# Linear attention of layer 1 in channel rows and 32x32 blocks, with the keys brought to token order by a VectorE turn and transfers within SBUF

### What is the reference?

```python
x = x + L1(_gn(x))

def L1(x, w_qkv, w_out, b_out, ln_scale):
    n = h * w                                     # 4096 tokens
    qkv = jnp.einsum('bhwc,cf->bhwf', x, w_qkv)
    q, k, v = jnp.split(qkv, 3, axis=-1)          # each (b, n, 4 heads, 32)
    q = jax.nn.softmax(q, axis=-1) * (1.0 / np.sqrt(DIM_HEAD))
    k = jax.nn.softmax(k, axis=1)                 # over the tokens
    v = v * (1.0 / n)
    context = jnp.einsum('bnhd,bnhe->bhde', k, v)
    out = jnp.einsum('bhde,bnhd->bnhe', context, q)
    out = jnp.einsum('bhwd,dc->bhwc', out, w_out) + b_out
    mu = jnp.mean(out, axis=-1, keepdims=True)
    var = jnp.mean(jnp.square(out - mu), axis=-1, keepdims=True)
    return (out - mu) * jax.lax.rsqrt(var + LN_EPS) * ln_scale
```

### Which lines change?

`linear` keeps an image in 32x32 blocks (partition: token within a group of 32, within its channel group; column: group of 32 tokens, channel of 32), and a VectorE transpose of 32x32 blocks, `turn`, takes it to channel rows and back. The input is loaded twice: in blocks by four transfers whose runs are 32 channels (`image_of`), and by tokens, as before. Queries and keys are computed by channels; the values are not computed, but the sum over tokens of input times keys is, and is multiplied by the values' weights afterwards. The exponentials of the keys are turned and then moved within SBUF by 16 transfers. Input biases enter at the evacuation or in the output's bias column, and the output's mean is taken out of the weights beforehand. The output is turned to blocks, squared and summed, normalised, and stored by four transfers with runs of 32 channels. The lines removed from the three engines' functions are those of the listing above and are left out of the diff below, as are the new semaphores.

```diff
         l_tok, l_chan, l_k_c = tiles_at(0), area[:, N:2 * N], area[:, 2 * N:3 * N]
-        qv = area[:, 3 * N:5 * N].rearrange("p (t f c) -> p t f c", f=2, c=C)
-        k_t, fin = tiles_at(5 * N), tiles_at(6 * N)
+        x_blk, q_c, k_t, fin = area[:, 3 * N:4 * N], area[:, 4 * N:5 * N], tiles_at(5 * N), area[:, 6 * N:7 * N]
+        k_b, q_t, o_c, o_b = fin, l_chan, l_k_c, area[:, 5 * N:6 * N]
         w_s = wp_all[:, 0:3 * C].rearrange("p (f c) -> p f c", f=3)
         lw_s = wn_s[:, :].rearrange("p (f c) -> p f c", f=3)
-        wo_s, ls_s, bl_s = wq_s[:, 0:C], wq_s[:, C:2 * C], wq_s[:, 2 * C:3 * C]
+        wo_s, bl_s, hm_s = wq_s[:, 0:C], wq_s[:, C:2 * C], wq_s[:, 2 * C:3 * C]
+        ls_s = wp_all[:, 3 * C:3 * C + HC]
+        bcol = st.sb("bcol", [P, 4])
...
+        mix, l_gt, lve, lrt, lsc, lsum = (late[:, i * P:(i + 1) * P] for i in range(6))
...
-        lj = [("x", g, 3 + g // 3) for g in range(NG)] + [("k", g, 10 + g // 4) for g in range(NG)]
-        lj += [("qv", g, 12 + g // 3) for g in range(2 * NG)]
-        lj += [("kt", g, 17 + g // 3) for g in range(NG)]
-        lj += sorted([("qt", g, 25 + g // 3) for g in range(NG)] + [("o", g, 28 + g // 2) for g in range(NG)], key=lambda j: j[2])
+        lj = [("k", g, 6 + (g + 1) // 3) for g in range(NG)] + [("q", g, 9 + g // 2) for g in range(NG)]
+        lj += [("o", g, 30 + g // 4) for g in range(NG)]
         LJ = len(lj)
-        FIRST = {kind: min(n for n, j in enumerate(lj) if j[0] == kind) for kind, _, _ in lj}
+        LOADS, STORES = 18 * 16, 4 * 16
+
+        def image_of(dram, b, g):
+            return dram[b, :, :].rearrange("(j s) c -> s j c", s=HC)[:, :, HC * g:HC * g + HC]
+
+        def evacuated(b, kind):
+            return b * LJ + after(lj, kind)
...
+                        for g in range(GROUPS):
+                            sp.dma_start(x_blk[HC * g:HC * g + HC, :].rearrange("p (j d) -> p j d", d=HC), image_of(mid, b, g)).then_inc(l_x, 16)
+                        sp.dma_start(w_s, A["l1_w_qkv"].rearrange("c (f d) -> c f d", d=C)).then_inc(l_x, 16)
+                        sp.dma_start(wo_s, A["l1_w_out"]).then_inc(l_x, 16)
+                        sp.dma_start(bl_s, A["l1_b_out"].broadcast_to([P, C])).then_inc(l_x, 16)
+                        sp.dma_start(bcol[:, 2:3], A["l1_b_out"].rearrange("o (c u) -> (o c) u", u=1)).then_inc(l_x, 16)
+                        for g in range(GROUPS):
+                            r = slice(HC * g, HC * g + HC)
+                            sp.dma_start(ls_s[r, :], bcast(A["l1_ln_scale"][r], HC)).then_inc(l_x, 16)
+                            sp.dma_start(hm_s[r, :].rearrange("p (o d) -> p o d", d=HC),
+                                         A["ident"][0:HC, 0:HC].unsqueeze(1).broadcast_to([HC, GROUPS, HC])).then_inc(l_x, 16)
                         for r in (slice(0, P // 2), slice(P // 2, P)):
                             sp.dma_start(l_tok[r, :, :], batch(mid, b)[r, :, :]).then_inc(l_x, 16)
-                        sp.dma_start(w_s, A["l1_w_qkv"].rearrange("c (f d) -> c f d", d=C)).then_inc(l_x, 16)
-                        sp.dma_start(wo_s, A["l1_w_out"]).then_inc(l_x, 16)
-                        sp.dma_start(ls_s, bcast(A["l1_ln_scale"], P)).then_inc(l_x, 16)
-                        sp.dma_start(bl_s, A["l1_b_out"].broadcast_to([P, C])).then_inc(l_x, 16)
+                    if slot == 14:
+                        sp.wait_ge(l_kb, b + 1)
+                        for h in range(GROUPS):
+                            kept = k_b[HC * h:HC * h + HC, :].rearrange("p (i u d) -> p i u d", u=GROUPS, d=HC)
+                            for u in range(GROUPS):
+                                sp.dma_start(k_t[HC * u:HC * u + HC, :, HC * h:HC * h + HC], kept[:, :, u, :]).then_inc(l_kt, 16)
                     if b + 2 < BATCH and slot < 3:
                         keep(b + 2, slot + 1)
                     if slot == LG - 1:
                         sp.wait_ge(l_fin, b + 1)
-                        for r in (slice(0, P // 2), slice(P // 2, P)):
-                            sp.dma_start(batch(out, b)[r, :, :], fin[r, :, :]).then_inc(l_out, 16)
+                        for g in range(GROUPS):
+                            sp.dma_start(image_of(out, b, g), fin[HC * g:HC * g + HC, :].rearrange("p (j d) -> p j d", d=HC)).then_inc(l_out, 16)
                     yield
...
+                    if slot == 3:
                         pe.wait_ge(l_stat, b + 1)
                         pe.matmul(ps_s[:, 0:2], gm_s[:, :], m2[:, :], start=True, stop=True).then_inc(l_gsum, 1)
...
+                    if slot == 6:
                         pe.wait_ge(l_nm, b + 1)
...
+                        pe.matmul(ps_s[:, 2:3], w_s[:, 0, :], sc[:, 3:4], start=True, stop=True)
+                        pe.matmul(ps_s[:, 3:4], w_s[:, 2, :], sc[:, 3:4], start=True, stop=True).then_inc(l_bias, 1)
+                    if slot == 8:
+                        pe.wait_ge(l_norm, b * 2 + 2)
+                        pe.matmul(ps_c[:, 3 * P:3 * P + 1], wo_s, bcol[:, 1:2], start=True, stop=True).then_inc(l_bl, 1)
                     for n, (kind, g, own) in enumerate(lj):
                         if own != slot:
                             continue
                         bank = ps[n % NB]
...
                         if n >= NB:
                             pe.wait_ge(l_act, b * LJ + n - NB + 1)
...
                         if kind == "k":
                             if g == 0:
...
+                                pe.wait_ge(l_norm, b * 2 + 1)
                             last = pe.matmul(bank[:, :], lw_s[:, 1, :], l_chan[:, g * 512:g * 512 + 512], start=True, stop=True)
...
+                        if kind == "q":
+                            last = pe.matmul(bank[:, :], lw_s[:, 0, :], l_chan[:, g * 512:g * 512 + 512], start=True, stop=True)
                         if kind == "o":
                             if g == 0:
                                 pe.wait_ge(l_mixc, b + 1)
...
+                            last = pe.matmul(bank[:, :], mix, q_c[:, g * 512:g * 512 + 512], start=True, stop=True)
                         last.then_inc(l_job, 1)
+                    if 17 <= slot < 25:
+                        if slot == 17:
+                            pe.wait_ge(l_kt, (b + 1) * GROUPS * GROUPS * 16)
+                        for t in range(NT // 8 * (slot - 17), NT // 8 * (slot - 16)):
+                            mm = pe.matmul(ps_c[:, 0:P], l_tok[:, t, :], k_t[:, t, :], start=t == 0, stop=t == NT - 1)
+                        if slot == 24:
+                            mm.then_inc(l_ctx, 1)
+                    if slot == 26:
+                        pe.wait_ge(l_gtc, b + 1)
+                        pe.matmul(ps_c[:, P:2 * P], lw_s[:, 2, :], l_gt, start=True, stop=True).then_inc(l_cv, 1)
+                    if slot == 28:
+                        pe.wait_ge(l_blk, b + 1)
+                        pe.matmul(ps_c[:, 2 * P:3 * P], blocks[:, :], wo_s, start=True, stop=True).then_inc(l_mix, 1)
+                    if slot == 34:
+                        pe.wait_ge(l_sq, b + 1)
+                        pe.matmul(vsum, hm_s, lsum, start=True, stop=True).then_inc(l_vs, 1)
                     yield
...
+                        bank, at = ps[n % NB][:, :], slice(g * 512, g * 512 + 512)
                         if kind == "k":
+                            ins = act.activation(l_k_c[:, at], bank, ACT.Copy)
+                        if kind == "q":
                             if g == 0:
                                 act.wait_ge(l_norm, b * 2 + 2)
...
+                            ins = act.activation(q_c[:, at], bank, ACT.Identity, bias=bcol[:, 0:1])
+                        if kind == "o":
+                            ins = act.activation(o_c[:, at], bank, ACT.Identity, bias=bcol[:, 2:3])
                         ins.then_inc(l_act, 1)
...
+                def turn(dst, src):
+                    return dve.transpose(dst.rearrange("p (j d) -> p j d", d=HC), src.rearrange("p (j d) -> p j d", d=HC))
+
+                q = q_t.rearrange("p (j d) -> p j d", d=HC)
+                per = [P, P, HC]
                 for slot in range(LG):
+                    if slot == 3:
+                        dve.wait_ge(l_x, b * LOADS + LOADS)
+                        step_l(turn(l_chan, x_blk))
+                        moments(l_chan, step_l, l_x, b * LOADS + LOADS, 0, l_stat)
+                    if slot == 5:
+                        variance(step_l, l_gsum, l_var, b)
+                    if slot == 6:
+                        scaling(step_l, l_std, l_nm, b)
+                        dve.tensor_scalar(lw_s[:, :, :], w_s[:, :, :], sc[:, 2:3], None, ALU.mult).then_inc(l_norm, 1)
                     if slot == 7:
...
+                        step_l(dve.tensor_reduce(kmax[:, :], wo_s, AX, ALU.add))
+                        step_l(dve.tensor_scalar(kmax[:, :], kmax[:, :], 1.0 / C, None, ALU.mult))
```

(126 more changed lines are left out.)

75 lines of the change are left out of this document (1 added, 74 removed).

### What does the profiler show before the change?

How to read it: one execution, slowest core, us unless ns; L and a number is a source line. 1 busy time by engine, 2 the same in 40 slices (tenths; PEclk the granted TensorE clock), 3 DMA queues, 4 the chain that set the end, 5 groups by cost and what they waited for, 6 DMA issues and landing times. The chain is left out here.

```text
span 8873.7 us, 105149 instructions
## 1 busy us (share of the span) xinstructions
PE 2830.9 (32%) x40912; PEld 2118.6 (24%) x40912; DVE 5744.7 (65%) x6519; ACT 1435.2 (16%) x3359; POOL 4464.1 (50%) x4748
## 2 busy tenths in 40 slices
PE   2012000110011101110011001102554776999997
PEld 1000000000001100000011000102333665888884
DVE  7578776878656576878566665655744764555553
ACT  1000000000001000000010001002221333444442
POOL 0777777777777777777777777770000000000000
PEclk6555555555555555555555555556777888999998
DMA  4444355444633343434633343331226233222225
GB/s 82 130 118 121 108 139 142 118 121 114 165 111 112 111 127 111 122 117 119 160 112 111 110 130 111 112 109 44 42 87 171 69 93 81 66 66 67 66 65 189
DMA packets 820688, 965.84 MB, mean 109 GB/s; under 512 B 281796, under 2 KB 641336, under 8 KB 815672
## 3 DMA queue, kind: packets, MB, share of 16 engines
q0 software_dynamic: 221184, 604.27, 23.1%
q1 hardware_dynamic: 571656, 320.70, 14.8%
q10 hardware_dynamic: 27440, 34.87, 1.1%
HBM read 797.09 MB, written 155.99 MB: 107 GB/s over the span
## 5 line engine op out<-in xcount | busy, mean ns | idle before, releaser
L520 POOL DMA_INDIRECT l_rec<-records,l_row x4608 | 4407.9, 957 | 1609.3 <-issue 1402.8
L1065 DVE TENSOR_TENSOR l_rec<-l_rec,l_psv 128x4608 f32<-128x4608 f32 x128 | 634.1, 4954 | 1611.3 <-DMA l_rec<-records,l_row 1611.2
L666 PE MATMUL l_pso<-l_wo,l_att_c 128*128 128x128 f32 x256 | 101.8, 501 | 4493.0 <-DVE l_att_t L1083 4483.6
L666 PEld LDWEIGHTS l_pso<-l_wo,l_att_c 128*128 128x128 f32 x256 | 64.1, 311 | 4557.9 <-DVE l_att_t L1083 4548.1
L2339 DVE COPY l3p_mix<-l3p_ps 128x512 f32<-128x512 f32 x1024 | 660.0, 686 | 581.8 <-PE l3p_ps L2215 581.8
L1083 DVE TENSOR_REDUCE l_att_t<-l_rec 128x128 f32<-128x4608 f32 x128 | 1004.4, 7847 | 4.4
L767 ACT ACTIVATE l_prob<-l_score,l_low 128x9 f32<-128x9 f32 x512 | 148.0, 291 | 5287.6 <-DVE l_low L1069 5287.6
L2301 ACT ACTIVATE l3p_mix<-l3p_ps 128x512 f32<-128x512 f32 x1024 | 556.6, 596 | 669.2 <-PE l3p_ps L2215 669.2
L1066 DVE TENSOR_REDUCE l_psv<-l_rec 128x144 f32<-128x4608 f32 x128 | 635.0, 4961 | 4.4
L1081 DVE TENSOR_TENSOR l_rec<-l_rec,l_psv 128x4608 f32<-128x4608 f32 x128 | 634.0, 4953 | 4.5
L2176 POOL COPY l3p_four<-l3p_fil 128x128 f32 (+1 forms) x64 | 18.7, 292 | 1201.2 <-PE l3p_psm L2268 1200.3
(11 more groups left out here) (355 smaller groups left out, 5384.2 us busy)
## 6 DMA issues: line engine op xcount, KB each, us to landing
l_rec<-records,l_row POOLq DMA_INDIRECT x4608, 2.7
l2b_w<-l_w SPq DMA_DIRECT2D x32, 1024.0 KB, 10.7
records<-l_area SPq DMA_DIRECT2D x48, 512.0 KB, 9.9
l_row<-meta SPq DMA_DIRECT2D x124, 154.0 KB, 2.4
l_x_hat<-l3a_xout ACTq DMA_DIRECT2D x32, 512.0 KB, 4.8
l3p_xin<-l_x_hat SPq DMA_DIRECT2D x128, 128.0 KB, 3.2
l_y_raw<-l3p_yr SPq DMA_DIRECT2D x64, 256.0 KB, 3.4
l3p_yin<-l_y_raw SPq DMA_DIRECT2D x128, 128.0 KB, 2.9
```

The costliest lines, as they stand in the source:

```text
L520: pool.indirect_dma_start(out=rec[:, r, c % HT, :], out_offset=None, in_=records[b].rearrange("r c d -> r (c d)"), in_offset=bass.Indirect ...
L666: pe.matmul(ps_p, att_c[:, :], wo0_s[:, :], start=True, stop=True).then_inc(s_proj, 1)
L1065: step(dve.tensor_tensor(keys, keys, asked.broadcast_to([P, GROUPS, TAPS * CORNERS, HC]), ALU.mult))
```

### How fast was the old version?

| | |
|---|---|
| Time, median of 3 runs | 8,879.96 us (8,873.57 to 8,881.27) |
| The profiled execution's own time | 8,875.48 us |
| Its span | 8,873.7 us, 105,149 instructions |
| TensorE matmul busy | 2,830.9 us (32%) |
| VectorE busy | 5,744.7 us (65%) |
| ScalarE busy | 1,435.2 us (16%) |
| GpSimd busy | 4,464.1 us (50%) |
| DMA packets | 820,688, of which 281,796 under 512 B |
| Mean granted TensorE clock | 0.649 |

### What was predicted before the run?

The prediction took GpSimd's gathers to bound the first 6,020 us, with only batch 3 exposed after them. It summed 8,880 + 23 (load) + 13 (store) + 20 (scattered runs) + 6 (row loads) = 8,942 us, range 8,900 to 9,015.

### What happened to the run time?

About level: a run takes 0.35% more time than it did.

The changed kernel takes 8,910.11 us (median of 9 runs, 8,903.74 to 8,918.30) against 8,879.96 us before: 30 us or 0.35% slower, ratio 1.0035 with a 95% interval of 1.0025 to 1.0046. Repeated in another session beside the kernel before, unaltered, it gave the same ratio, 1.0035 (1.0020 to 1.0049).

What follows compares the result with a forecast made beforehand.

Steps and rivals of the forecast that it cites:

- a case to which the prediction gave 0.11: The whole kernel's time stays within 0.2% of the kernel before; chance 0.11.
- Gathers of the first 6,020 us, stretched issues: In the first 6,020 us, bound by gathers, the linear attention of three batches lies in slack; no cost was added for stretched issues.
- Row loads held back in the queue: Beside the gathers, the changed kernel's transfers hold the row loads back in the queue: 6 us allowed.
- Load of the last image: Batch 3's input load, 16,384 runs of 128 bytes beside the token load, rises from 15.5 to about 38 us (+23).
- Its computation: In batch 3, VectorE is the serial engine, losing 96 small instructions and gaining five passes; computation stays near 122 us.
- Its store: Batch 3's output store, now 16,384 runs, rises from 13.8 to about 27 us (+13).
- Scattered 128-byte runs: 128-byte runs scattered over DRAM may cost 20 us more over the load, keys and store.
- VectorE's slack: VectorE waited 1,611.2 us for the gathers' data; the linear attention of three batches was said to lie there.
- 24 us for a set of short runs: Each set of 16,384 runs of 128 bytes takes 24 us, at a full queue's 1.46 us per thousand packets.
- The prediction's rival: Short runs cost no more per byte and emptied ScalarE and TensorE shorten computation by 25 us: about 8,860 us; faster, 0.07.
- The keys' move: The transfers of the keys, 16,384 runs, run beside VectorE's query work of about 30 us, leaving the computation's time unchanged.

### Why the prediction came out as it did

The prediction was slower by 62 us, 8,942 us, in a range of 8,900 to 9,015 us; measured were 8,910 us, slower by 30 us. The direction and the range held, but partly by luck. The sum did not hold in most of its terms: the transfers cost far less than it said, and the largest cost, which made up for a good part of that, was not in it. With that cost alone taken away the changed kernel took 8,892.1 us, below the range and within 0.2% of the kernel before, a case to which the prediction gave 0.11. The parts, from traces of the kernel before, the changed kernel and its repeat:

| Part | Predicted | Measured |
|---|---|---|
| Gathers of the first 6,020 us, stretched issues | 0 | +18 to +19 |
| Row loads held back in the queue | +6 | 0 |
| Load of the last image | +23 | +16 to +17 |
| Its computation | 0 | -7 to -8 |
| Its store | +13 | +1.4 |
| Scattered 128-byte runs | +20 | in the load and store above |
| Sum | +62 | +28 to +29 |

All figures are in us.

**The main cause is the stretched gather issues.** The prediction said that the linear attention of three images lies in VectorE's slack, and priced nothing there but 6 us for row loads. That step failed. VectorE's time is indeed free there: 18 further passes with one operand in PSUM left the kernel before at 8,877.9 us (8,884.7 us beside it). But VectorE and GpSimd are not independent. Each whole pass of VectorE whose two inputs both lie in SBUF holds up one gather's issue, 4.0 to 5.2 us instead of 0.95 us, and GpSimd's issuing is what bounds those 6,020 us: VectorE waited 1,611 us for the gathers' data, GpSimd under 2 us for VectorE. The change raised the number of such passes beside the gathers from five to ten: the addition of the bias went (three passes), the square and the multiplication by the reciprocal deviation came (three each), and the learned scale stayed in SBUF (two), where the old kernel had copied it to PSUM. Their issues were stretched by 17.5 us in all before and by 35.5 us after, 18 of the 30 us. The same 18 extra passes with the second operand in SBUF took 8,941.4 us. In the changed kernel, reading the two factors of the normalisation (reciprocal deviation and learned scale) from PSUM instead brought it to 8,892.1 us, 0.07% above the kernel before instead of 0.35%, with every transfer unchanged. With that and a semaphore of its own for the token load it took 8,884.2 us beside 8,884.1 us of the kernel before. How the prediction could have seen it: the page gave the gathers a mean of 957 ns and the trace a median of 946 ns and a maximum of 5,159 ns, and the five above 4 us lie under two lines of `linear`, the addition of the bias and that of the residual, both with two inputs in SBUF.

The Trainium skill, SBUF — State Buffer, "Who interferes with whom", says that a VectorE instruction with two SBUF inputs contends with a GpSimd instruction that reads SBUF, and the trace agrees, if the gather's issue is such an instruction (it takes its row numbers from an SBUF tile): 4.0 to 5.2 us under each such pass. The same section reports that a tensor_tensor did not stall a transfer issued from GpSimd, and infers that generating descriptors does not need what it takes. For the indirect gathers of this kernel the runs show a stall, 62.2 us over 18 passes; why the two differ no run tests.

**The load was right in kind and over-sized.** Predicted was 38 us, measured 31.8 to 32.3 us. The reason given, 16,384 short runs, was the smaller part. The load grew because the image is loaded twice and VectorE waits for both copies: with the token copy on a semaphore of its own the wait fell to 19.9 us, 12 of the 16 to 17 us. The remaining 4.4 us are the short runs and the eight more small loads together. No run takes the small loads away, but in that trace they end the wait: they are issued 0.47 us apart, eight of them 3.8 us, and the DMA engines are busy under 40% in the last 4.5 us before the first turn. So most of the 4.4 us is argued to be theirs. (The prediction's 24 us for a set of short runs would also have made the load 39.5 us, not 38.)

**The store was mis-sized.** The rate was taken from a window with packets of mostly 256 bytes, as time per packet, and 128-byte packets were given the same time. That made 24 us; how it became a store of 27 us is not said. Measured, the store of the same 2.1 MB took 15.2 us as 16,384 runs of 128 bytes and 13.8 us as 4,096 runs of 512. The DMA queues in the two windows, before and after (packets, MB, share of 16 engines):

```profile
q1 hardware_dynamic: 4128, 2.10, 67.9%
```

```profile
q1 hardware_dynamic: 16448, 2.10, 113.0%
```

Four times the packets at the same bytes took 1.1 times the time. The shares are the packets' times added up, and at 113% they must overlap, so a time per packet does not add up to a duration. From the first packet to the last the old store took 10.5 us (some 200 GB/s) and the new one 11.8 us (some 177 GB/s): it went by bytes, a little slower in short runs. The allowance of 20 us for scattered runs had no row behind it, and nothing is left for it to pay: the store rose by 1.4 us and the load by at most 4.4 us beside the token copy. The prediction's rival, that short runs cost no more per byte, was thus nearly right; the 25 us that it gave the computation were 7 to 8.

**The keys' move was read rightly.** It was to run beside VectorE's work on the queries. It took 13.6 us, from 6,175.5 us to the first product at 6,189.1 us, while VectorE worked on the queries until 6,207.3 us, but for 3.7 us in which it waited for ScalarE; the product was ready at 6,199.3 us and waited for VectorE.

**The computation was nearly right.** Predicted unchanged at 122 us, it fell by 7 to 8 us. The 96 narrow normalising instructions had cost 16.9 us and the five added passes cost 22 us; the saving came from shorter waits for TensorE and ScalarE, VectorE's idle time falling from 49 to 35 us in the stretch.

**The row loads did not matter.** GpSimd waited no longer between gathers than before (idle 1,609.3 and 1,614.5 us, of which the start of the stage took 205.9 and 209.8 us).

The changed kernel's first trace has 13 us more in the gathers, because every ordinary issue took 948 ns instead of 945 ns, and 7 us more in the unchanged layers 2 and 3. The longer issues hold for the first image as well, before any changed code runs, and the repeat, whose issues took 946 ns and whose later layers took 1 us less than the kernel before's, timed the same ratio; neither is a cost of the change.

### What carries over to other kernels?

When GpSimd's issue of gathers bounds a stage, VectorE's slack is not free for every instruction: look up the longest and not the mean issue, see what runs beside it, and keep one input of each long two-tensor pass in PSUM. When a transfer's runs get shorter, price it by bytes as well as by packets, and if no row has packets of that size, give both figures as the bounds. And when data is loaded in two layouts, let each consumer wait only for the copy that it reads.

### What did the runs show of the hardware that was not expected?

- A VectorE tensor_tensor of 128x4096 fp32 with both inputs in SBUF (4.4 us) delays GpSimd's issue of an indirect gather to 4.0 to 5.2 us, once per pass. Under a pass with one input in PSUM, a reduction or a 32x32 transpose, each of the same 4.4 us, the issues that begin take 0.94 to 0.95 us. VectorE itself is hardly slowed: the passes with two SBUF inputs took 4.41 to 4.48 us, the others 4.40 to 4.45.
- Moving 2.1 MB within SBUF in 16,384 runs of 128 bytes took 13.6 us, 154 GB/s, at a DMA share of 92.5%. Storing as much to DRAM in such runs took 15.2 us, 138 GB/s. The Trainium skill, DMA: Bandwidth & Descriptors, "Specifications", gives 512 bytes as the least size for line rate because smaller ones are read, modified and written; here the store in 128-byte runs was 10% slower than the one in 512-byte runs.
- A 32x32-block transpose of 128x4096 fp32 on VectorE takes 4.45 us, as long as any other pass over the same tile, so turning a tile from blocks to channel rows costs one pass.
